# Reordering the steps of the attention heads: output products one pair later, output projection two pairs later

### What is the reference?

```python
qkv = silu(hidden_states @ qkv_w.T)            # q, k, v of 32 heads of 128
scores = einsum('bhnd,bhmd->bhnm', cq, ck) * diag_decay
intra = einsum('bhnm,bhmd->bhnd', scores, cv)  # the heads' outputs
xf = xf * rsqrt(mean(xf * xf, axis=-1) + EPS)  # over all 4096 channels
normed = norm_w * xf
gate = sigmoid(hidden_states @ gate_w.T)
return gate * normed @ out_w.T
```

### What was edited?

The list becomes the same for every pair: V if a new group of four heads begins, Q, Q, G, S, S, then O, O of the pair before, then W of the pair before that one. The outputs of the last pair follow at the end, and the tail of the list (W of the last two pairs around N) stays. Three special cases of the list go: Q of the next pair ahead of the first pair's and the next to last pair's outputs, and G behind S in the last pair. The masked scores `sm` get four buffers instead of two, since a pair's scores are read one pair later.

```diff
     for p in range(PAIRS):
-        a, b = 2 * p, 2 * p + 1
-        scores, outputs = [("S", a), ("S", b)], [("O", a), ("O", b)]
         if p % 2 == 0:
             steps += [("V", p // 2, 0), ("V", p // 2, 1)]
-        if p in (0, last - 1):
-            steps += [("Q", a), ("Q", b), ("G", p)] + scores + [("Q", a + 2)] + outputs
-        elif p == 1:
-            steps += [("Q", b), ("G", p)] + scores + projected(p - 1) + outputs
-        elif p < last:
-            steps += [("Q", a), ("Q", b), ("G", p)] + scores + projected(p - 1) + outputs
-        else:
-            steps += [("Q", b)] + projected(p - 2) + scores + [("G", p)] + outputs
+        steps += [("Q", 2 * p), ("Q", 2 * p + 1), ("G", p), ("S", 2 * p), ("S", 2 * p + 1)]
+        if p:
+            steps += [("O", 2 * p - 2), ("O", 2 * p - 1)]
+        if p > 1:
+            steps += projected(p - 2)
+    steps += [("O", 2 * last), ("O", 2 * last + 1)]
...
-        sm = sb("sm", [P, 2, TOK], F32, att)
+        sm = sb("sm", [P, 4, TOK], F32, att)
...
-                                   sm[:, h % 2, col(t)], start=True, stop=True)
+                                   sm[:, h % 4, col(t)], start=True, stop=True)
...
-                if h >= 2:
-                    dve.wait_ge(o_done, h - 1)
+                if h >= 4:
+                    dve.wait_ge(o_done, h - 3)
...
-                dve.tensor_tensor(sm[:, h % 2, :].rearrange("p (t b n) -> p t b n", t=TILES, n=SEQ),
+                dve.tensor_tensor(sm[:, h % 4, :].rearrange("p (t b n) -> p t b n", t=TILES, n=SEQ),
```

### What does the profiler show before the change?

One profiled execution on the slowest core, in us unless ns is written; L12 is line 12 of the kernel. 1 busy time (PEld: TensorE's weight loads), 2 busy tenths in 40 slices (PEclk: granted clock), 3 DMA queues, 4 the chain that ended last, 5 costly groups with the idle time before them and its releaser, 6 DMA issues.

```text
span 345.2 us, 7934 instructions; the slowest of 8 cores (339.7 to 345.2 us)
## 1 busy us (share of the span) xinstructions
PE 330.9 (96%) x2981; PEld 317.3 (92%) x2981; DVE 186.2 (54%) x253; ACT 183.2 (53%) x279; POOL 33.6 (10%) x34
## 2 busy tenths in 40 slices
PE   6699799999999999999999999999999899999996
PEld 6679789998989899999989998999999899999996
DVE  0455467675356476454654556545546656545524
ACT  1356457584365675464656556554656356664321
POOL 2001110014710101100110102011011000000000
PEclk9699989999999999999999999999999999999999
DMA  5699996533976373667438374835532004652001
GB/s 80 172 326 334 302 344 223 226 123 124 282 259 196 114 229 122 228 251 269 123 123 273 123 234 153 318 114 195 161 114 93 1 2 147 208 197 91 3 0 63
DMA packets 10997, 59.89 MB, mean 174 GB/s; under 512 B 1840, under 2 KB 2384, under 8 KB 5584
## 3 DMA queue, kind: packets, MB, share of 16 engines
q1 hardware_dynamic: 9648, 54.03, 46.9%
q0 software_dynamic: 880, 5.08, 4.6%
q10 hardware_dynamic: 432, 0.27, 0.2%
HBM read 58.85 MB, written 0.52 MB: 172 GB/s over the span
## 4 chain that ended last, share of the span: by engine, by line
PE 81%; DMA 10%; DVE 3%; ACT 2%; issue 2%; SPq 0%; ACTq 0%; DVEq 0%
PE bank L298 22%; PE bank L300 21%; PE bank L299 21%; DMA raw<-weights_dram 8%; PE bank L413 4%; PE bank L417 4%; PE bank L412 4%; PE bank L453 4%; PE bank L440 2%; DMA side<-cond_w_dram,cond_at 2%; DVE w_lo L776 1%; DMA const<-consts_dram 1%; ACT w_hi L648 1%; PE bank L574 1%; DVE res L911 1%
## 5 line engine op out<-in xcount | busy, mean ns | idle before, releaser
L776 DVE TENSOR_TENSOR w_lo<-raw,w_hi 128x1024 fp32r<-128x1024 f32 (+1 forms) x86 | 98.6, 1156 | 64.4 <-ACT w_hi L648 63.9
L298 PE MATMUL bank<-t_hi,w_hi 128*128 128x256 f32 x384 | 108.9, 284 | 0.0
L299 PE MATMUL bank<-t_lo,w_hi 128*128 128x256 f32 x384 | 107.9, 281 | 0.0
L300 PE MATMUL bank<-t_hi,w_lo 128*128 128x256 f32 x384 | 107.9, 281 | 0.0
L648 ACT ACTIVATE w_hi<-raw 128x1024 fp32r<-128x1024 f32 (+1 forms) x86 | 84.4, 994 | 14.5 <-DMA raw<-weights_dram 13.3
L298 PEld LDWEIGHTS bank<-t_hi,w_hi 128*128 128x128 f32 x384 | 72.4, 189 | 0.9 <-issue 0.4
L299 PEld LDWEIGHTS bank<-t_lo,w_hi 128*128 128x128 f32 x384 | 72.4, 189 | 0.3
L300 PEld LDWEIGHTS bank<-t_hi,w_lo 128*128 128x128 f32 x384 | 72.4, 189 | 0.0
L298 PE MATMUL bank<-go_hi,w_hi 128*128 128x256 f32 x128 | 37.9, 296 | 0.5 <-DVE go_lo L807 0.3
L360 POOL TENSOR_TENSOR sq_acc<-sq_acc,sq 128x512 f32<-128x512 f32 x14 | 18.1, 1292 | 190.8 <-ACT sq L684 190.8
L299 PE MATMUL bank<-go_lo,w_hi 128*128 128x256 f32 x128 | 36.5, 285 | 0.0
(11 more groups left out here) (129 smaller groups left out, 516.0 us busy)
## 6 DMA issues: line engine op xcount, KB each, us to landing
raw<-weights_dram SPq DMA_DIRECT2D x39, 1024.0 KB, 6.1
raw<-ffn_w_dram SPq DMA_DIRECT2D x11, 768.0 KB, 4.3
mask_sb<-masks_dram SPq DMA_DIRECT2D x8, 256.0 KB, 6.2
raw<-weights_dram SPq DMA_DIRECT2D x2, 512.0 KB, 6.7
side<-lin_n_dram POOLq DMA_DIRECT2D x1, 1024.0 KB, 6.3
side<-lin_t_dram POOLq DMA_DIRECT2D x1, 1024.0 KB, 6.5
side<-x_tok_dram SPq DMA_DIRECT2D x1, 512.0 KB, 8.4
xt<-x_t_dram SPq DMA_DIRECT2D x1, 512.0 KB
```

Of the source, the lines that this page charges most:

```text
L298: pe.matmul(dst, l_h, r_h, start=first, stop=False, skip_group_check=shared)
L299: pe.matmul(dst, l_h, r_l, start=False, stop=False, skip_group_check=shared)
L300: return pe.matmul(dst, l_l, r_h, start=False, stop=last, skip_group_check=shared)
L776: dve.tensor_tensor(lo, src, hi.bitcast(F32), ALU.subtract).then_inc(lo_done, 1)
```

### How long did it take before?

| what | before |
|---|---|
| time, median of three runs | 347.57 us (347.02 to 348.78) |
| profiled execution: span of the slowest core (core 1) | 345.2 us |
| spans of all cores in it | 339.7 to 345.2 us |
| TensorE matmul busy | 330.9 us, 96% |
| VectorE busy | 186.2 us, 54% |
| ScalarE busy | 183.2 us, 53% |
| TensorE on the chain that ended last | 81% |
| DMA on that chain | 10% |

### Did it help?

Change in run time: +1.1%.

The kernel became slower: 351.29 us against 347.29 us before (medians of four executions each), ratio 1.0107 (95% interval 1.0075 to 1.0139).

A forecast was written before the change was run, and what follows sets the result against it. The prediction took TensorE, 96% busy, to bound the attention. Its terms of +0.9 us (start), -0.9 us (end) and -0.5 us (switches) summed to -0.5 us, giving 347.0 us, range 345.2 to 349.3 us.

The forecast's parts named there:

- TensorE bounds the attention, and no product is removed.: Attention: TensorE is 96% busy, waits for no other engine in ordinary pairs; only few waits and switches can move.
- Start, +0.9 us: Second pair's scores: the 2.3 us wait ends at the same time, with one pair's outputs, 0.89 us, added behind: +0.9 us.
- End, -0.9 us: Last pairs: the gate comes earlier, so waits for the square (0.6 us) and rounded gated outputs (0.3 us) go: -0.9 us.
- Switches, -0.5 us: Each pair: one switch between product kinds goes, 0.07 us in some 14 pairs, 1.0 us, half counted: -0.5 us.
- The rival that was named, 350 us by a lower clock behind a longer wait: Second pair: a wait of about 3.2 us lowers the clock, slowing the next projections: about 350 us; slower overall 0.18.

### Why was the prediction wrong?

The main cause: the change carries the eight indirect gathers of the adapter's rows along, since GpSimd issues them behind the square of pair 3, and that square moved by one pair. With them, updates of TensorE's semaphores on one die come late, in the changed kernel by up to 5.8 us. Before, the gathers ran under part of the values projection and the queries, keys and gate of pair 4; on core 1 GpSimd was done with them 0.5 us ahead of the scores (94.1 and 94.6 us); updates came at most 3.5 us late, which cost two cores 1.3 to 1.4 us and the others less. After, no values projection stands between the square and the scores: GpSimd is done with the gathers about 1 us behind the moment at which the scores of pair 5 are due (102.7 us on core 5; core 0, at the same point of its list until then, starts these scores at 101.8 us), and the update of the second query and key, which the scores need, comes 5.2 to 5.8 us late. On the slowest core TensorE loses 3.7 us to halts and the wait, its granted clock falls to the lower level, which adds another 2.4 us behind them, and the cores of that die lose 4.5 to 6.1 us. With nothing but the gathers put behind the square of pair 2, the changed kernel took 348.34 us, ratio 1.0012 (0.9989 to 1.0034) to the kernel before (an update came 3.3 us late there too, but GpSimd was done with the gathers 3.4 us ahead of the scores on that core, and TensorE did not stop); with nothing but the gathers put one pair later in the kernel before, that one took 352.01 us, ratio 1.0105, against 1.0107 for the change.

Step by step:

- **"TensorE bounds the attention, and no product is removed."** Right: 96% busy before and after. The claim that went with it, that all that can move is a few waits and the switches between kinds of product, is the step that failed. The list of steps sets what every engine issues and when, GpSimd too; the prediction listed the effects on TensorE, ScalarE and VectorE and left out the DMA whose trigger is a square. A trace of it stood in the waits of the kernel before: the claim that TensorE waits for no other engine in ordinary pairs passed over the second of its two waits for a query and key there, 0.5 us at the scores of pair 4, ended by an update that came 3.3 us late under the gathers.
- **Start, +0.9 us** (the first pair's outputs come behind the wait of the second pair). Not seen. The scores of pair 4 start at 92.5 us before and 88.5 us after, means of the eight cores, with 3.9 us of outputs and output projection of the earlier pairs (0.95 to 1.0 and 2.9) still to come: 92.4 us, no difference. The assumption that the wait would end at the same time missed: the second pair's last query and key was evicted at 41.4 us before and 40.7 us after on the mean, and single cores scatter between 39.4 and 43.5 us. The wait itself, which was to grow from 2.3 to 3.2 us, is 1.6 us before and 1.7 us after in the mean of the cores and 2.7 and 2.3 us at the longest.
- **End, -0.9 us** (both waits go, since the last gate comes earlier). Mis-sized, as only a part was gained: from the last pair's first scores to the end it took 82.7 us before and 83.5 to 84.1 us after, with 1.2 us more to do in it (outputs 1.1 and output projection 2.9 instead of a gate, 2.8), so between 0.4 us gained and 0.2 lost. The wait for the square at N did go (0.6 us). The wait for the rounded gated outputs grew from 0.3 to 0.6 us, and moved one pair up. The timeline of the tail on core 5 shows it:

```profile
265.66 1.28 ACT L716 ACT_TABLE_LOAD   x1
...
267.06 0.58 ACT L678 ACTIVATE sq<-bank 128x512 f32<-128x512 f32 x1
...
269.29 0.73 POOL L357 TENSOR_TENSOR sq_acc<-sq_acc 128x256 f32<-128x256 f32 x1
269.39 1.17 DVE L801 TENSOR_TENSOR go_lo<-t,go_hi 128x512 fp32r<-128x512 f32 x1 [0.88 <-ACT go_hi L682]
```

  The table load behind the last gate no longer delays the square of the last pair but that of the pair ahead of it, and `go_lo`, which takes 0.69 us elsewhere, took 1.17 us beside a GpSimd addition that began 0.10 us earlier. It took as long in the same pair before, at 259.3 us on core 1, where TensorE did not have to wait for it. The Trainium skill, "SBUF — State Buffer", section Terms, says that VectorE and GpSimd share a pair of ports which one instruction holds to its end, and that the loser waits. By that rule `go_lo` would start its work at 270.02 us, where the addition ends, and be done at 270.71 us; the trace agrees to 0.15 us, as it was done at 270.56 us.
- **Switches, -0.5 us** (one switch between kinds of product fewer in each pair). Wrong in sign. From the scores of pair 6 to those of pair 14 it took 125.1 to 125.4 us before and 125.5 to 125.6 us after: about 0.05 us more in each pair. On the chain the eight output products take 1.09 to 1.13 us behind the scores, where they took 0.89 us behind an output projection, and the first projection product behind them still pays its 0.08 us. The switch was not saved, only moved.
- **The rival that was named, 350 us by a lower clock behind a longer wait.** The clock did fall behind idle time, but at the scores of pair 5 instead of pair 2, and the idle time had another source; that its 350 us lies near the 351.29 us measured is luck. In the start, where it was expected, fewer cores showed the lower level than before (one of eight, where it was four).

What the order of the steps costs without the gathers' move is the 1.0012 of the kernel with them put back, with an interval that holds 1, no change. It fits the start, end and switch terms as measured (about 0, 0 and +0.7 us). Two ordinary transfers of GpSimd, behind the squares of pairs 7 and 11, moved along too; in the stretch from the scores of pair 6 to those of pair 14, where both lie, they and the switches together cost 0.4 us.

What stays open: how the gathers hold the updates. An ordinary transfer of as many bytes (1.25 MB, the table's first rows) on the same queue, in place of the gathers, held no update in either order, so it is not the bytes; but it also was one transfer instead of eight and moved in 272 packets instead of 384, and which of these differences counts was not tried. Nor do these runs, each recorded by the profiler, tell whether the hold comes without its records. The Trainium skill, "NOTIFIC — the notification-queue block", section 7.1, states that in one of its modes the block that writes the records stalls their producer when a ring of records is full; no run here shows whether that is what happened.

### What carries over to other kernels?

When a step is moved, list everything that counts on its semaphore, with the DMAs of GpSimd first: a transfer triggered by that step moves too, and what it then meets decides the price. Place indirect gathers where the engines' results are needed some projections later, not ahead of a product that needs the last one at once; here that alone was worth 1%. When the busiest engine idles, add the clock: on the slowest core the lower level added 2.4 us to the 3.7 us that halts and a wait had cost before.

### What did the runs show of the hardware?

- Semaphore updates of TensorE came up to 5.9 us late with eight indirect gathers from GpSimd, on the cores of one die, and not measurably late (0.1 us) with one ordinary transfer of as many bytes. Updates of ScalarE, VectorE and GpSimd did not (0.02 us at most). TensorE itself halted between products that waited for nothing (1.16 us at the longest).
- TensorE's granted clock fell to the lower level behind such halts (2.5 us of idle time between 100 and 108 us on the slowest core) and stayed there for 3.4 or 6.8 us on the four cores of that die; starts of projection products then lie 0.21 us apart instead of 0.12.
